# One sum of four steps for the softmax denominator, and another order of the scores

## What was changed

GpSimd adds pair 0 and pair 1 of a half-group as before, and then adds the two sums into one. TensorE makes three denominator passes for a half-group: over the sum of the first four steps (placed behind the value matmuls of its round), over pair 2 and over pair 3 (placed as before). GpSimd so makes five additions for a half-group in place of four. The waits are renumbered to match; the normalisation stands two pairs earlier in GpSimd's program. A round keeps its 8 tiles (T) and 8 scores (S), and their order goes from TSTSTSTSTSTSTSST to TSTSTSTSTSTSSTST: two scores now stand ahead of the seventh tile and one between it and the eighth; before, one stood ahead of the seventh and two ahead of the eighth.

```diff
--- before.py
+++ after.py
@@ -93,6 +93,24 @@
 PS = 4
 ONES_LAG = 4
 SPREAD_AT = KT + 2
+SUMS = 5
+SUM_AT = (1, 2, 4, 5)
+QUAD_AT = 3
+PASSES = 3
+
+
+def sums(q):
+
+    return SUMS * (q // 4) + SUM_AT[q % 4]
+
+
+def quads(q):
+
+    return SUMS * (q // 4) + QUAD_AT
+
+
+FIRST_ORDER = "TSTSTSST"
+ORDER = "TSTSTSTSTSTSSTST"
 QK_LOADS = 3 * (SB + 1)
 RING = 3
 SCORES = GH * KT
@@ -565,7 +583,7 @@
 
             pe.sem_inc(lead.pv_done, PS)
             pe.sem_inc(lead.den_read, 1)
-            pe.sem_inc(lead.ones_done, 2)
+            pe.sem_inc(lead.ones_done, PASSES)
             pe.wait_ge(consts, 4)
             with pe.Fori(0, NCH - 3) as c:
                 chunk(c)
@@ -664,10 +682,17 @@
         def _(pool):
             def add_pair(b, q):
 
-                pool.wait_ge(ones_done, PAIRS * b + q + 1)
-                pool.wait_ge(exp_done, GH * (BSTEPS * b + 2 * q + 2))
+                q += PAIRS * b
+                passes = PASSES * (q // 4)
+                pool.wait_ge(ones_done, passes + (PASSES - 1, PASSES, 1, PASSES + 1)[q % 4])
+                pool.wait_ge(exp_done, GH * (2 * q + 2))
+                if q % 4 == 2:
+                    pool.wait_ge(sum_done, quads(q) + 2)
                 slot = 2 * q % PS
                 nc.gpsimd.tensor_tensor(psum[q % 2][:], probs[:, slot], probs[:, slot + 1], ALU.add).then_inc(sum_done, 1)
+                if q % 4 == 1:
+                    pool.wait_ge(sum_done, sums(q) + 2)
+                    nc.gpsimd.tensor_tensor(psum[1][:], psum[0][:], psum[1][:], ALU.add).then_inc(sum_done, 1)
 
             def normalise(b, h):
                 pool.wait_ge(o_stored[h % 2], DMA * (GROUPS * b + h // 2 + 1))
@@ -675,7 +700,7 @@
                 pool.wait_ge(inv_done, HALVES * b + h + 1)
                 nc.gpsimd.tensor_tensor(o_fin[h % 2][:], o_raw[h % 2][:], den[h % 2][:], ALU.mult).then_inc(o_done, 1)
 
-            BEFORE = 10
+            BEFORE = 8
             def batch(b):
                 for q in range(BEFORE, PAIRS + BEFORE):
                     if q % 4 == BEFORE % 4:
@@ -688,7 +713,7 @@
                 if q == 2:
                     lead.all_stored(pool)
                 if q in (2, 3, 4):
-                    pool.wait_ge(sum_done, q + 3)
+                    pool.wait_ge(sum_done, (quads(q) if q % 4 == 1 else sums(q)) + 2)
                     nc.gpsimd.memset(ks[q - 1][STACK:MROWS].bitcast(F32), 1.0).then_inc(rows_set, 1)
                     pool.wait_ge(rows_set, q + 1)
             for b in range(BATCH):
@@ -702,7 +727,9 @@
                     if j == 0:
 
                         act.wait_ge(pv_done, BSTEPS * b + s + 1)
-                        act.wait_ge(sum_done, PAIRS * b + s // 2 + 1)
+                        p = (BSTEPS * b + s - PS) // 2
+                        if p >= 0:
+                            act.wait_ge(sum_done, sums(p) + 2)
                     nc.scalar.activation(probs[:, s % PS, j], st_ps[(GH * s + j) % SCORES % RING][:], ACT.Exp,
                                          scale=SCALE).then_inc(exp_done, 1)
 
@@ -726,7 +753,7 @@
         @block.vector
         def _(dve):
             def spread(b, h):
-                dve.wait_ge(ones_done, PAIRS * b + KT // 2 * (h + 1) + 2)
+                dve.wait_ge(ones_done, PASSES * (HALVES * b + h + 2))
                 dve.wait_ge(o_done, HALVES * b + h + 1)
                 nc.vector.transpose(den[h % 2][:], den_ps[:]).then_inc(den_read, 1)
 
@@ -794,7 +821,6 @@
                 mm.then_inc(pv_done, 1)
 
             def weigh_ones(b, q):
-                first, last = q % (KT // 2) == 0, q % (KT // 2) == KT // 2 - 1
                 if not added(b, q):
                     for part in range(2):
                         for j in range(GH):
@@ -802,34 +828,40 @@
                                                   start=False, stop=part == 1)
                     mm.then_inc(ones_done, 1)
                     return
-                pe.wait_ge(sum_done, PAIRS * b + q + 3)
-                if isinstance(b, int) and b == 0 and q == 0:
+                first, last = q % 4 == 1, q % 4 == 3
+                pe.wait_ge(sum_done, (quads if first else sums)(PAIRS * b + q) + 2)
+                if isinstance(b, int) and b == 0 and q == 1:
                     pe.wait_ge(pj_free, over)
                 if first:
-                    pe.wait_ge(den_read, HALVES * b + q // (KT // 2) + 1)
+                    pe.wait_ge(den_read, HALVES * b + q // 4 + 1)
                 for j in range(GH):
                     mm = nc.tensor.matmul(den_ps[j * DH:(j + 1) * DH], ones[:], psum[q % 2][:, j],
                                           start=first, stop=last)
                 mm.then_inc(ones_done, 1)
 
+            def tile_or_score(b, s, kind, k):
+
+                if kind == "T":
+                    n = MTILES + AHEAD + PER * s + k
+                    if exists(b, n, BTILES):
+                        lead.scores_for_max(pe, b, n)
+                elif exists(b, s + k // GH, BSTEPS):
+                    scores(b, s + k // GH, k % GH)
+
             def step(b, s):
-                tiles = [n for n in range(MTILES + AHEAD + PER * s, MTILES + AHEAD + PER * (s + 1))
-                         if exists(b, n, BTILES)]
-                for j in range(GH):
-                    last = j == GH - 1 and s % 2 == 0
-                    if last and exists(b, s, BSTEPS):
-                        scores(b, s, j)
-                    for n in tiles[j:j + 1]:
-                        lead.scores_for_max(pe, b, n)
-                    if not last and exists(b, s, BSTEPS):
-                        scores(b, s, j)
                 if s % 2:
                     return
-                if s >= ONES_LAG:
-                    weigh_ones(b, (s - ONES_LAG) // 2)
+                at, order = (s - 1, ORDER) if s else (0, FIRST_ORDER)
+                for i, kind in enumerate(order):
+                    tile_or_score(b, at, kind, order[:i].count(kind))
+                q = (s - ONES_LAG) // 2
+                if q >= 0 and q % 4 > 1:
+                    weigh_ones(b, q)
                 for v in (s - 2, s - 1):
                     if v >= 0 and exists(b, v, BSTEPS):
                         weigh_v(b, v)
+                if q >= 0 and q % 4 == 1:
+                    weigh_ones(b, q)
 
             for s in range(ONES_LAG):
                 step(0, s)
```

## The program it belongs to

```python
scores = jnp.einsum('bhsd,bhtd->bhst', qh, kh) / np.sqrt(D_K)
attn = jax.nn.softmax(scores, axis=-1)
out = jnp.einsum('bhst,bhtd->bhsd', attn, vh)
```

## Baseline

| | |
|---|---|
| median of 3 runs | 1978.37 us (1975.62 to 1978.82) |
| the profiled execution | 1977.19 us, its span 1975.3 us |
| PE busy, share of the span | 96% |
| DVE busy | 74% |
| ACT busy | 54% |
| POOL busy | 49% |
| 800 to 900 us (attention): PE, DVE, ACT, POOL busy | 99.57, 76.98, 62.04, 70.03 us |
| granted TensorE clock in that stretch | 1.00 |

### One profiled run, no edit

One profiled execution on the slowest core, in us unless ns is written; L12 is line 12 of the kernel. 1 busy time (PEld: TensorE's weight loads), 2 busy tenths in 40 slices (PEclk: granted clock), 3 DMA queues, 4 the chain that ended last, 5 costly groups with the idle time before them and its releaser, 6 DMA issues. The chain is left out here.

```text
span 1975.3 us, 27371 instructions
## 1 busy us (share of the span) xinstructions
PE 1892.7 (96%) x9546; PEld 1241.1 (63%) x9546; DVE 1468.0 (74%) x2499; ACT 1074.7 (54%) x1878; POOL 973.5 (49%) x405
## 2 busy tenths in 40 slices
PE   7999999999999999999999996885999999999997
PEld 5888885444444444444444433664888888888886
DVE  6455766777777777777777743895878988988976
ACT  3222225566666666666666663554655656656654
POOL 1000005776776667776777664893333333333332
PEclk9999999999999999999999998997999999999999
DMA  7658559133322233433321004993010210110110
GB/s 261 221 213 257 186 164 235 29 87 81 86 60 60 59 87 87 86 87 81 86 58 41 7 12 160 334 335 134 0 65 1 64 59 6 64 52 13 64 43 23
DMA packets 120014, 200.00 MB, mean 101 GB/s; under 512 B 10961, under 2 KB 43729, under 8 KB 119889
## 3 DMA queue, kind: packets, MB, share of 16 engines
q1 hardware_dynamic: 119888, 198.48, 34.7%
HBM read 122.43 MB, written 75.50 MB: 100 GB/s over the span
## 5 line engine op out<-in xcount | busy, mean ns | idle before, releaser
L207 DVE TENSOR_REDUCE att_mx<-att_sm 128x1 f32<-128x512 f32 x1024 | 627.1, 682 | 183.6 <-PE att_sm L200 183.6
L670 POOL TENSOR_TENSOR att_psum<-att_probs 128x2048 f32<-128x2048 f32 x127 | 580.5, 4571 | 302.9 <-ACT att_probs L706 302.7
L706 ACT ACTIVATE att_probs<-att_st 128x512 f32<-128x512 f32 x1024 | 531.6, 604 | 276.2 <-PE att_st L778 271.9
L200 PE MATMUL att_sm<-att_ks,att_qs 96*128 96x512 f32 x1024 | 438.9, 430 | 1.0 <-DVE att_mx L207 1.0
L1368 POOL TENSOR_TENSOR ffn_a<-ffn_a,ffn_v 128x512 f32<-128x512 f32 x128 | 219.1, 1712 | 386.6 <-DVE ffn_v L1389 386.6
L778 PE MATMUL att_st<-att_qs,att_ks 98*128 98x512 f32 x1024 | 391.3, 404 | 6.8 <-ACT att_probs L706 3.5
L200 PEld LDWEIGHTS att_sm<-att_ks,att_qs 96*128 96x128 f32 x1024 | 193.0, 189 | 205.0 <-issue 101.4
L792 PE MATMUL att_o<-att_probs,att_vg 128*32 128x512 f32 x2048 | 244.3, 595 | 0.0
L778 PEld LDWEIGHTS att_st<-att_qs,att_ks 98*128 98x128 f32 x1024 | 194.5, 191 | 59.9 <-ACT att_probs L706 17.6
L1311 ACT ACTIVATE ffn_g<-ffn_v,ffn_lower_bias 128x512 f32<-128x512 f32 x128 | 92.8, 725 | 235.2 <-DVE ffn_v L1389 235.2
L1522 PE MATMUL ffn_h<-ffn_x_hi,wf_hi 128*128 128x512 f32 x512 | 205.3, 401 | 4.7 <-DVE ffn_x_lo L1443 4.7
(11 more groups left out here) (136 smaller groups left out, 2670.1 us busy)
## 6 DMA issues: line engine op xcount, KB each, us to landing
att_qs<-q_hi SPq DMA_DIRECT2D x64, 256.0 KB, 9.2
att_ks<-k_hi SPq DMA_DIRECT2D x32, 512.0 KB, 9.4
prj_ct<-in_ctxT SPq DMA_DIRECT2D x8, 1024.0 KB, 9.3
prj_xt<-in_x SPq DMA_DIRECT2D x8, 1024.0 KB, 11.6
k_hi<-prj_kh SPq DMA_DIRECT2D x8, 1024.0 KB, 4.7
k_lo<-prj_kl SPq DMA_DIRECT2D x8, 1024.0 KB, 6.9
v<-prj_vt SPq DMA_DIRECT2D x8, 1024.0 KB, 4.4
att_qs<-q_lo SPq DMA_DIRECT2D x32, 256.0 KB, 7.9
```

The source lines that it names most:

```text
L200: nc.tensor.matmul(self.sm_ps[i % RING][:], self.qs[g][0:STACK, half, j, st * P:(st + 1) * P], self.ks[g][0:STACK, j, th * NT:(th + 1) * N ...
L207: nc.vector.tensor_reduce(self.mx2[h % 2][:, i // SB, i % SB:i % SB + 1], self.sm_ps[i % RING][:], AX_X, ALU.max).then_inc(self.sm_read, 1)
L670: nc.gpsimd.tensor_tensor(psum[q % 2][:], probs[:, slot], probs[:, slot + 1], ALU.add).then_inc(sum_done, 1)
L706: nc.scalar.activation(probs[:, s % PS, j], st_ps[(GH * s + j) % SCORES % RING][:], ACT.Exp, scale=SCALE).then_inc(exp_done, 1)
```

## A guess before measuring

GpSimd's chain of pair 1, new addition and pair 2 was to use up TensorE's saving: some +1 us over the half-groups and about +4 us at the attention's end, nothing from the order, giving 1982.5 us, range 1972 to 1990 us.

## Timing with the edit

Slower: a run takes 0.61% more time than it did.

The kernel after the change takes 1989.53 us (median of 6 runs, 1984.41 to 1993.45), beside 1977.69 us for the kernel before (6 runs). The ratio is 1.0061, with a 95% interval of 1.0044 to 1.0077: it is slower by 0.6%, some 12 us. The profiled spans are 1987.5 and 1975.3 us, 12.2 us apart, at the same granted clock (0.984).

A forecast was written before the change was run, and what follows sets the result against it.

The forecast's parts named there:

- A dropped pass: TensorE in the attention: each dropped denominator pass lies on its path, 0.89 us, 32 of them 28 us; alone, 1950 us.
- Pair 1, the new addition and pair 2: GpSimd, each half-group: one chain of three times 4.57 us, 13.7 us, so TensorE's 0.89 us is waited away at one score.
- 0.2 us of hand-overs: End of GpSimd's chain: estimated time between instructions and engines, putting the next exponentials at about 838.12 instead of 838.08.
- The new order of scores: TensorE's rounds: claimed to gain nothing, as the eighth tile waits for VectorE's reductions, which run without a break.
- the other side that the prediction named: Order saves some 0.1 us in each of 128 rounds, hand-overs shorter: about 1968 us; faster by over 0.2% had 0.17.
- Sum over the 28 half-groups between the ends: Attention's half-groups: each within about 0.1 us of before, some +1 us in all.
- The end of the attention: Last half-groups: later pair 2 and rounds lacking tiles make the end longer, together about +4 us.
- The half-group before the last: End of the attention: about a microsecond more there, because its rounds lack tiles.
- the 2.9 that was said: End of the attention: pair 2 at least 9.14 us after pair 1, before 6.29; 2.9 us more ahead of the last passes.
- the forecast sign: Whole kernel: slower by over 0.2%, chance 0.46; within 0.2% had 0.37, faster by over 0.2% had 0.17.

## Review

### Why the prediction was right on the side and short on the size

The main cause of the slowdown is a chain on GpSimd. In each half-group the addition of pair 1, the new addition of the two sums (4.58 us) and the addition of pair 2 follow one another, and only then may ScalarE write the exponentials of the next half-group into pair 2's slots. That chain takes 14.11 us from the start of pair 1 to those exponentials, where the kernel before had 13.86 us between the same two points (824.21 and 838.07). The 0.89 us that TensorE saves is waited away, about 1 us ahead of the first denominator pass and 1 us ahead of the last score of the next round. This chain makes some 8 of the 12.2 us by which the spans differ: 4.5 in the half-groups of the middle and about 3.5 of the 5.0 at the end. Three runs show it: with the new addition over half the width the time fell from 1989.5 to 1950.7 us, and the same exponentials started 13.02 us after pair 1; over seven eighths of it, 0.54 us less addition made each half-group 0.53 us shorter (1971.3 us); and with the fourth pass put back the distance of half-groups did not change (27.95 and 27.94 us).

Point by point:

- A dropped pass frees 0.89 us on TensorE, 28 us in all. The length of the one round holds: without the pass it takes 5.97 us (first tiles at 825.68 and 831.65), the others 6.82. But even freed of the chain by the half-width addition a half-group gains only 0.64 us over the kernel with the new order alone (26.85 and 27.49 us apart). The likely reason, seen in the traces and not tested, is VectorE: in the short round its maxima and transposes run on into the next round, where its first reduction starts 0.81 us after the first tile (in the kernel after at 832.46) and not 0.54. With the half-width addition three weight loads of that round start uncovered behind a wait for VectorE where one does otherwise, and the round takes 7.06 us and not 6.82.
- Pair 1, the new addition and pair 2 were said to take 13.7 us, plus 0.2 us of hand-overs, and the freed 0.89 us to be waited away at one score of each half-group. Right in kind, though half of the waiting stands ahead of the first denominator pass, and the hand-overs were sized too small. The trace has 0.08 us from the end of pair 1 to the new addition, 0.16 from there to pair 2 and 0.13 from there to ScalarE, 0.37 us in all. Together with the additions that gives the 14.11 us. This is the term that was mis-sized: a loss of about 0.25 us for each half-group and not of about 0.04.
- "The new order of scores gains nothing in this account: the eighth tile waits for VectorE's reductions." This step failed: in the kernel before the eighth tile's load waits for nothing (824.91). The new order alone took the kernel before from 1977.1 to 1969.0 us (ratio 0.9958, 0.9943 to 0.9972), 0.29 us for each half-group; the other side that the prediction named, some 0.1 us for each round, was near it (0.07 us). The rounds show the time at the weight load of the seventh tile, which stood uncovered behind its wait: in the kernel before, the matmul behind that tile starts 0.33 us after it, in the new order 0.23. The Trainium skill, "TensorE: Matmul & The Clock Gate", Part 2, section "Step-by-step: what each phase is for", has weight loads pulled ahead of running matmuls; the trace agrees for the second to fourth tile of a round, whose loads wait for nothing (they start 0.23 us ahead of their matmuls), and shows the seventh tile's load and matmul starting together at 824.31 and 824.32.
- The two misses partly cancel, and that is luck: the forecast range, 1972 to 1990 us, holds the measured 1989.5 us, and with the old order the same change took 1992.7 us, beside 1977.1 for the kernel before. Beside the chain the order gives back only about 3 of its 8 us. By the timeline the places where it saves lie between the chain's start and its end in three of a half-group's four rounds.
- Sum over the 28 half-groups between the ends: about +1 us was said, and the traces have +4.5 us (0.16 us each: 0.25 of the chain less about 0.09 of the order).
- The end of the attention: +4 us was said, +5.0 us is in the traces. The half-group before the last is 1.0 us longer, as said. In the last one pair 2 starts 9.37 us after pair 1, where it was 6.29: 3.1 us, near the 2.9 that was said, of which 0.6 comes back as the pass over its sum now follows at once. The forecast did not have the last 1.4 us: after the idle 2.02 us TensorE was granted 0.66 of its clock from 1205 to 1210 us, and one pass with its value matmuls took 4.03 us and not 2.60. With the addition cut short in the first and last two half-groups the kernel took 1979.3 us, and in its trace the end was back at 45.3 us (before 45.5, after 50.4).
- Left out: 1.8 us before the third half-group. There GpSimd also writes rows of ones between the pairs (3.51 us each). That the new addition collides with these is not shown: pair 1 of the third half-group starts at 381.24 in the kernel after, at 382.62 with the half-width addition, and at 381.39 with the addition cut to 128x64 there; with no such addition it starts at 379.45 (before) and 379.63 (new order alone). So the addition's length does not decide it, and this part stays open, as does 1.0 us behind the attention, where the traces of the eight kernels lie between 771.6 and 773.1 us.

The predicted time was 1982.5 us against 1989.5 measured: the loss has the forecast sign, to which the prediction gave no more than 0.46, and is about two and a half times as large as forecast (+12 against +4.8 us). The forecast's own terms, +1 and +4 us, add up to 1983.4 us from the median before (1978.37) and to 1982.2 us from the profiled execution (1977.19); 1982.5 stands between them.

### What to carry to other kernels

Work that moves from the busiest engine to an idle one is paid for by position and not by share: GpSimd was busy for 70% of the stretch and had room for the addition, but not between two pairs whose buffers the next stage was waiting for. Before such a move, measure the distance from the chain's first input to the first consumer of its last output in the kernel before (here 13.86 us) and hold the new chain against it, with every hand-over counted. A chain that just fits costs nothing and wins nothing: to keep the time that the busiest engine saves, it has to be shorter by that time too (here 13.02 us or less). And where an in-order engine has a wait in mid-round, put enough independent work ahead of it to cover the operand load behind the wait as well: here the order that does so was worth 8 us alone, and it is the part of this change to keep.

### What the runs showed of the hardware

- Two dependent instructions on GpSimd with a semaphore between them are not free: 0.08 us from the end of the pair's addition to the new addition, and 0.16 to 0.17 us from the new addition to the next pair. The Trainium skill, "GPSIMD Engine Reference", section 2.1 "Instruction dispatch", asks for such a wait between two dependent GpSimd instructions. Where no such wait stood between them, the next instruction started at the end of the one before: in the kernel before the normalisation started at 800.96, the addition ahead of it covers 796.43 to 801.00.
- GpSimd's float32 addition takes 4.58 us over 128x2048, 4.04 over 128x1792, 2.39 over 128x1024 and 0.32 over 128x64, close to a straight line through about 0.2 us. The Trainium skill, "GPSIMD Engine Reference", section 3.1 "Elementwise — side-by-side cycle accounting", has 4.497 us for 2048 elements, and the trace agrees within 2%.
- A weight load that is held until it starts together with its own matmul adds 0.10 us to the distance to the next matmul (0.33 in place of 0.23 us). A load that waited for VectorE but started 0.10 us ahead of its matmul (823.12 and 823.22) added nothing to speak of (0.24 us).
- At the lower of TensorE's two clock levels a denominator pass takes 1.71 us to the start of the value matmuls behind it (1206.52 to 1208.23), at the higher 0.88 us (1196.72 to 1197.60). The clock had fallen there behind 2.02 us of idle time.
